# A graph-network kernel: scratch arrays on 128 lanes, node tables moved as 120 and 5 lanes, run rows counted from the fifteenth strip on

### What does this kernel compute?

```python
h = relu(layernorm(x)); x = x + L0(h)   # 3 graph convolutions: segment_sum(norm * (h @ W.T)[src], dst)
h = relu(layernorm(x)); x = x + L1(h)   # messages: mlp(concat(h[src], h[dst], edge_feat)), segment_sum, + node mlp
h = relu(layernorm(x)); x = x + L2(h)   # attention: segment_max, exp, segment_sum, tanh
h = relu(layernorm(x)); x = x + L3(h)   # mean of neighbours, two linear maps, batch norm, relu
return x
```

### Which lines change?

Four parts:

1. `F_dram` and `S_dram` get 128 x 425 rows instead of 125 x 425, and the SBUF tiles that are moved to and from them (`zeros`, `Dr`, `SO`, the broadcast rows `ROWS` and `src_32`) are moved on 128 lanes. Lanes 125 to 127 carry nothing that is used.
2. Transfers of node tables (`X`, `H`, `Y`, `NF`, the lent blocks of `CT`, `dst_runs`, `src_runs`, `out`), which stay on 125 lanes, are issued as two transfers, of lanes 0 to 119 and 120 to 124.
3. `SO` is zeroed on lanes 96 to 127 once, ahead of the chunks.
4. `count_row` is called first at strip 14 instead of strip 2, and more densely from strip 137 on, so that the fiftieth call is at strip 149 as before. The square root of the variances moves from strip 87 to strip 97.

```diff
+LANES = (slice(0, 120), slice(120, 125))
+FULL = 128
+ROWS_FROM, ROWS_DENSE = 14, 137
...
-        F_dram = nc.dram_tensor("dst_part_at_first_edge", [E, D], fp32).ap()
-        S_dram = nc.dram_tensor("running_sums", [E, D], fp32).ap()
+        F_dram = nc.dram_tensor("dst_part_at_first_edge", [FULL * T, D], fp32).ap()
+        S_dram = nc.dram_tensor("running_sums", [FULL * T, D], fp32).ap()
...
-            sp.dma_start(X[:, :, :], x.rearrange("(b p) c -> p b c", p=P)).then_inc(ld_x, 16)
+            for lanes in LANES:
+                sp.dma_start(X[lanes, :, :], x.rearrange("(b p) c -> p b c", p=P)[lanes]).then_inc(ld_x, 16)
...
                     for b in LENT_AT[i]:
-                        sp.dma_start(CT_dram[:, b, :], CT_lent[:, b, :]).then_inc(ct_stored, 16)
+                        for lanes in LANES:
+                            sp.dma_start(CT_dram[lanes, b, :], CT_lent[lanes, b, :]).then_inc(ct_stored, 16)
...
-                        sp.dma_start(F_dram.rearrange("(p j) c -> p (j c)", p=P)[:, w0:w0 + ZW], zeros[:, :]).then_inc(d_zero[t], 16)
+                        sp.dma_start(F_dram.rearrange("(p j) c -> p (j c)", p=FULL)[:, w0:w0 + ZW], zeros[:, :]).then_inc(d_zero[t], 16)
...
-                sp.dma_start(Dr[:, slot, :, :], F_runs[:, bass.ds(i * G, G), :]).then_inc(ld_d[slot], 16)
+                sp.dma_start(Dr_all[:, slot, :, :], F_runs[:, bass.ds(i * G, G), :]).then_inc(ld_d[slot], 16)
...
-                sp.dma_start(S_runs[:, bass.ds(i * G, G), :], SO[:, c % 2, :, :]).then_inc(st_s[c % 2], 16)
+                sp.dma_start(S_runs[:, bass.ds(i * G, G), :], SO_all[:, c % 2, :, :]).then_inc(st_s[c % 2], 16)
...
-            sp.dma_start(NF, NF_dram.rearrange("(b p) c -> p b c", p=P)).then_inc(nf_back, 16)
+            for lanes in LANES:
+                sp.dma_start(NF[lanes], NF_dram.rearrange("(b p) c -> p b c", p=P)[lanes]).then_inc(nf_back, 16)
...
-                sp.dma_start(out.rearrange("(b p) c -> p b c", p=P)[:, G * g:G * g + G, :], X[:, G * g:G * g + G, :]
-                             ).then_inc(stored, 16)
-            sp.wait_ge(stored, 16 * NG)
+                for lanes in LANES:
+                    sp.dma_start(out.rearrange("(b p) c -> p b c", p=P)[lanes, G * g:G * g + G, :], X[lanes, G * g:G * g + G, :]
+                                 ).then_inc(stored, 16)
+            sp.wait_ge(stored, 32 * NG)
...
+            link(dve.memset(SO_all[96:FULL], 0.0))
...
+            n_rows = 0
             for w in range(NWIN):
...
-                if w % 3 == 2 and w // 3 < 2 * B:
-                    count_row(w // 3)
-                elif w < 3 * B:
+                if n_rows < 2 * B and w >= ROWS_FROM and (w % 3 == 2 or w >= ROWS_DENSE and w % 3 == 0):
+                    count_row(n_rows)
+                    n_rows += 1
+                elif w < 3 * B and w % 3 < 2:
...
-                elif w == 87:
+                elif w == 97:
                     act.wait_ge(x_var, 1)
```

More of the change, by code:

```diff
@@ L91, in build_program @@
         Q_dram = nc.dram_tensor("dst_part", [N, D], fp32).ap()
-        F_dram = nc.dram_tensor("dst_part_at_first_edge", [E, D], fp32).ap()
-        S_dram = nc.dram_tensor("running_sums", [E, D], fp32).ap()
+        F_dram = nc.dram_tensor("dst_part_at_first_edge", [FULL * T, D], fp32).ap()
+        S_dram = nc.dram_tensor("running_sums", [FULL * T, D], fp32).ap()
         NF_dram = nc.dram_tensor("node_part", [N, D], fp32).ap()
         CT_dram = nc.dram_tensor("lent_counts", [P, B - LENT, N], fp16).ap()
[L96 to L101, removed]
+        F_runs = F_dram.rearrange("(p j) c -> p j c", p=FULL)
+        S_runs = S_dram.rearrange("(p j) c -> p j c", p=FULL)
+        CT_all = sb("counts_T", [FULL, B, NPAD], fp16)
+        CT = CT_all[0:P, :, :]
+        CT_words = CT_all[:, :, :].rearrange("p b n -> p (b n)").bitcast(fp32)
         NWORDS = B * NPAD // 2
@@ L112, in build_program @@
         WT = sb("weights", [128, 8, D], fp32)
-        ROWS = sb("node_row_params", [P, 4, D], fp32)
+        ROWS_all = sb("node_row_params", [FULL, 4, D], fp32)
+        ROWS = ROWS_all[0:P, :, :]
         node_id = sb("node_id", [P, B], fp32)
@@ L123, in build_program @@
         ecols = sb("ecols", [D, 6], fp32)
-        zeros = sb("zeros", [P, ZW], fp32)
+        zeros = sb("zeros", [FULL, ZW], fp32)
         esum = sb("esum", [D, 2, len(STAT_GROUPS)], fp32)
@@ L169, in build_program @@
         squares = take(P, G * P)
-        SO, Dr = (take(P, 2 * G * D).rearrange("p (s k c) -> p s k c", s=2, k=G) for _ in range(2))
+        SO_all, Dr_all = (take(FULL, 2 * G * D).rearrange("p (s k c) -> p s k c", s=2, k=G) for _ in range(2))
+        SO, Dr = SO_all[0:P], Dr_all[0:P]
         same = take(P, T)
@@ L191, in build_program @@
         src_idx = take(P, T).bitcast(i32)
-        NF = CT_words[:, NWORDS - B * D:].rearrange("p (b c) -> p b c", c=D)
+        NF = CT_words[0:P, NWORDS - B * D:].rearrange("p (b c) -> p b c", c=D)
         by_pe = take(D, 500)
-        src_32 = take(P, 500).bitcast(i32)
+        src_32_all = take(FULL, 500).bitcast(i32)
+        src_32 = src_32_all[0:P, :]
         src_16 = take(P, 250).bitcast(i16)
@@ L369, in _ @@
             sp.wait_ge(runs_below_sum, 1)
-            sp.dma_start(X[:, :, :], x.rearrange("(b p) c -> p b c", p=P)).then_inc(ld_x, 16)
+            for lanes in LANES:
+                sp.dma_start(X[lanes, :, :], x.rearrange("(b p) c -> p b c", p=P)[lanes]).then_inc(ld_x, 16)
             for k, row in enumerate((11, 12, 13, 4)):
-                sp.dma_start(ROWS[:, k, :], bias_rows[row:row + 1, :].to_broadcast([P, D])).then_inc(ld_p, 16)
+                sp.dma_start(ROWS_all[:, k, :], bias_rows[row:row + 1, :].to_broadcast([FULL, D])).then_inc(ld_p, 16)
             for t in range(4):
@@ L405, in _ @@
             for k in range(4):
-                sp.dma_start(ROWS[:, k, :], bias_rows[14 + k:15 + k, :].to_broadcast([P, D])).then_inc(ld_p, 16)
-            sp.dma_start(dst_sb, dst_runs).then_inc(ld_dst, 16)
+                sp.dma_start(ROWS_all[:, k, :], bias_rows[14 + k:15 + k, :].to_broadcast([FULL, D])).then_inc(ld_p, 16)
+            for lanes in LANES:
+                sp.dma_start(dst_sb[lanes], dst_runs[lanes]).then_inc(ld_dst, 16)
             sp.wait_ge(pq_ready, 1)
-            sp.dma_start(Q_dram.rearrange("(b p) c -> p b c", p=P), H).then_inc(q_stored, 16)
+            for lanes in LANES:
+                sp.dma_start(Q_dram.rearrange("(b p) c -> p b c", p=P)[lanes], H[lanes]).then_inc(q_stored, 16)
             sp.wait_ge(pq_ready, 2)
-            sp.dma_start(P_dram.rearrange("(b p) c -> p b c", p=P), Y).then_inc(p_stored, 16)
+            for lanes in LANES:
+                sp.dma_start(P_dram.rearrange("(b p) c -> p b c", p=P)[lanes], Y[lanes]).then_inc(p_stored, 16)
             sp.wait_ge(ea_ones, 1)
-            sp.dma_start(src_idx, src_runs).then_inc(ld_idx, 16)
+            for lanes in LANES:
+                sp.dma_start(src_idx[lanes], src_runs[lanes]).then_inc(ld_idx, 16)
             def load_attr(it, c):
@@ L432, in store @@
                 sp.wait_ge(s_step, i * G + G)
-                sp.dma_start(S_runs[:, bass.ds(i * G, G), :], SO[:, c % 2, :, :]).then_inc(st_s[c % 2], 16)
+                sp.dma_start(S_runs[:, bass.ds(i * G, G), :], SO_all[:, c % 2, :, :]).then_inc(st_s[c % 2], 16)
             def load_src(g):
                 reach(sp, src_read, g)
-                sp.dma_start(src_32, src_last_steps[:, bass.ds(g * (4 * P) + BY_PE * P, 4 * P)].to_broadcast([P, 4 * P])).then_inc(src_loaded, 16)
+                sp.dma_start(src_32_all, src_last_steps[:, bass.ds(g * (4 * P) + BY_PE * P, 4 * P)].to_broadcast([FULL, 4 * P])).then_inc(src_loaded, 16)
             def traffic(it, c):
@@ L453, in _ @@
             sp.wait_ge(prod_used, EDGE_PRODUCTS + 3 * NG + 1)
-            sp.dma_start(NF_dram.rearrange("(b p) c -> p b c", p=P), NF).then_inc(nf_stored, 16)
+            for lanes in LANES:
+                sp.dma_start(NF_dram.rearrange("(b p) c -> p b c", p=P)[lanes], NF[lanes]).then_inc(nf_stored, 16)
             load_dst(0, 0)
-            sp.wait_ge(nf_stored, 16)
+            sp.wait_ge(nf_stored, 32)
             load_src(0)
@@ L463, in _ @@
             sp.wait_ge(rpart_psum, NCH)
-            sp.dma_start(NF, NF_dram.rearrange("(b p) c -> p b c", p=P)).then_inc(nf_back, 16)
+            for lanes in LANES:
+                sp.dma_start(NF[lanes], NF_dram.rearrange("(b p) c -> p b c", p=P)[lanes]).then_inc(nf_back, 16)
             sp.wait_ge(node_part_done, 1)
             for b in range(2):
-                sp.dma_start(CT_lent[:, b, :], CT_dram[:, b, :]).then_inc(ct_back, 16)
+                for lanes in LANES:
+                    sp.dma_start(CT_lent[lanes, b, :], CT_dram[lanes, b, :]).then_inc(ct_back, 16)
             sp.wait_ge(layer_done, 2)
             for k, row in enumerate((18, 19, 20, 9)):
```

(48 more changed lines are left out.)

### Where does the old version spend its time?

One profiled execution on the slowest core, in us unless ns is written; L12 is line 12 of the kernel. 1 busy time (PEld: TensorE's weight loads), 2 busy tenths in 40 slices (PEclk: granted clock), 3 DMA queues, 4 the chain that ended last, 5 costly groups with the idle time before them and its releaser, 6 DMA issues.

```text
span 1725.3 us, 24977 instructions
## 1 busy us (share of the span) xinstructions
PE 1351.9 (78%) x6709; PEld 842.9 (49%) x6709; DVE 1259.4 (73%) x3812; ACT 760.4 (44%) x1398; POOL 825.8 (48%) x658
## 2 busy tenths in 40 slices
PE   5556666788999965899999999999622578788593
PEld 4233333444555555567767676677422322222352
DVE  8799999513232162689998998998578999996635
ACT  0588888443444420233333333333101679888110
POOL 2532322000000038888888888888552478888001
PEclk9798889898999975899999999999556589899797
DMA  2111111233322114344444444444311000000001
GB/s 51 35 46 45 46 46 36 85 112 115 102 96 82 43 39 112 96 123 117 118 122 119 118 119 122 120 119 122 90 55 76 0 1 1 1 0 1 3 1 28
DMA packets 103788, 119.06 MB, mean 69 GB/s; under 512 B 54124, under 2 KB 95909, under 8 KB 103710
## 3 DMA queue, kind: packets, MB, share of 16 engines
q1 hardware_dynamic: 70366, 87.98, 16.2%
q0 software_dynamic: 33344, 30.15, 8.0%
HBM read 66.11 MB, written 51.49 MB: 68 GB/s over the span
## 4 chain that ended last, share of the span: by engine, by line
DVE 38%; PE 21%; DMA 15%; issue 10%; POOL 9%; ACT 4%; SPq 2%; DVEq 1%; ACTq 0%; POOLq 0%
PE PS L1321 10%; POOL arena L548 8%; DMA arena<-src_part,counts_T 7%; DVE arena L670 7%; DVE arena L669 6%; DVE PS L1104 4%; DMA running_sums<-arena 3%; DVE arena L1125 3%; DVE arena L966 3%; PE PS L1359 2%; DMA dst_part_at_first_edge<-zeros 2%; ACT arena L1741 2%; DVE arena L952 2%; DVE arena L942 1%; POOL dst_part_at_first_edge L531 1%
## 5 line engine op out<-in xcount | busy, mean ns | idle before, releaser
L548 POOL DMA_INDIRECT arena<-src_part,counts_T x345 | 437.6, 1268 | 105.2 <-issue 77.2
L1269 PE MATMUL PS<-arena 125*125 125x500 f16 x588 | 167.9, 446 | 98.9 <-DVE arena L670 75.6
L577 POOL TENSOR_TENSOR arena<-arena 125x500 f32<-125x500 f32 (+1 forms) x175 | 196.5, 1153 | 91.3 <-ACT arena L1741 90.4
L1321 PE MATMUL PS<-counts_T,arena 125*96 125x500 f16 (+1 forms) x1050 | 218.7, 365 | 6.7 <-DVE arena L774 6.7
L1548 PE MATMUL PS<-arena 125*97 125x500 f32 (+1 forms) x350 | 179.1, 617 | 41.3 <-DVE arena L1125 35.3
L670 DVE TENSOR_SCALAR arena<-arena 125x500 f16<-125x500 int16 x588 | 206.1, 351 | 0.0
L1269 PEld LDWEIGHTS PS<-arena 125*125 125x125 bf16 x588 | 93.2, 161 | 173.6 <-issue 148.4
L1321 PEld LDWEIGHTS PS<-counts_T,arena 125*96 125x96 f16 x1050 | 120.7, 127 | 108.6 <-issue 37.8
L1711 ACT ACTIVATE arena<-arena 125x480 f32<-125x480 f32 x85 | 51.4, 605 | 270.1 <-DVE arena L990 270.0
L509 POOL DMA_INDIRECT arena<-dst_runs,row_of x50 | 88.0, 1760 | 170.3 <-ACT arena L1613 159.2
L1477 PE MATMUL PS<-arena,counts_T 125*96 125x500 f16 x380 | 151.5, 399 | 19.2 <-DVE arena L942 19.2
(11 more groups left out here) (343 smaller groups left out, 2597.5 us busy)
## 6 DMA issues: line engine op xcount, KB each, us to landing
dst_part_at_first_edge<-zeros SPq DMA_DIRECT2D x120, 166.0 KB
arena<-dst_part_at_first_edge SPq DMA_DIRECT2D x85, 234.4 KB
running_sums<-arena SPq DMA_DIRECT2D x85, 234.4 KB
arena<-src_part,counts_T POOLq DMA_INDIRECT x345, 4.5
counts_T<-src_last_steps SPq DMA_DIRECT2D x21, 244.1 KB
lent_counts<-counts_T SPq DMA_DIRECT2D x6, 762.9 KB
counts_T<-lent_counts SPq DMA_DIRECT2D x6, 762.9 KB
X<-x SPq DMA_DIRECT2D x2, 1171.9 KB
```

What stands on the lines that cost most here:

```text
L548: pool.indirect_dma_start(out=Z[:, slot, k, :], out_offset=None, in_=P_dram, in_offset=bass.IndirectOffsetOnAxis(ap=src_idx[:, i * G + k:i ...
L577: pool.tensor_tensor(v, v, dst_rows[:, k % 2, 0, 0:nn], ALU.add).then_inc(att_added, 1)
L1269: pe.matmul(PS[0:P, bass.ds(regs[j], B * W)], onehotL[:, hot(s), :], onehotR[hot(s)], start=False, stop=True, skip_group_check=True).then_ ...
L1321: last = pe.matmul(PS[0:D, 512 * (k % 2):512 * (k % 2) + nn], SPL[:, s, b, :] if isinstance(b, int) else SPL[:, s, bass.ds(b, 1), :].rearr ...
```

### What were the times without the change?

| what | value |
|---|---|
| median of 3 runs | 1722.52 us |
| the profiled execution, its own time / its span | 1727.18 us / 1725.3 us |
| busy: TensorE, VectorE, ScalarE, GpSimd | 78%, 73%, 44%, 48% |
| strips of the count matrix | about 40 to 303 us |
| graph convolutions | about 324 to 603 us |
| chunks of the message layer | about 676 to 1227 us |
| first gather of run rows, issue to landing | 39.32 to 62.08 us |
| return of the node table (1171.9 KB) | 20.59 us |
| last VectorE instruction ends | 1715.37 us |

### Did it help?

Change in run time: -1.4%.

The changed kernel took 1699.35 us (median of 4 runs, 1698.92 to 1701.30), beside 1723.86 us for the kernel before in the same comparison: ratio 0.9855, 95% interval 0.9831 to 0.9879. The profiled execution took 1699.4 us, with a span of 1697.5 us, which is 27.8 us less than the span before. The profiled execution of before, 1727.18 us, was slower than each of the four timed ones, so the differences between the two traces add up to 3.3 us more than the 24.5 us between the medians.

What follows compares the result with a forecast made beforehand. The prediction took GpSimd's gathers to bound the message chunks and only waits on slow 125-lane transfers to come back. Savings of 9, 8, 3, 5 and 5 us, less up to 1 for zeroing `SO`, sum to 29: 1693 us, range 1677 to 1709.

Steps and rivals of the forecast that it cites:

- The strips, minus 9 us: While the count matrix is built: first gather, asked for at strip 14, has landed, saving VectorE's wait behind ScalarE, 9 us.
- no new wait comes where the rows are dense: In the count matrix's strips: the denser run rows add no wait to the 9 us saved.
- The convolutions, minus 8 us: Graph convolutions: TensorE's 8.3 us wait for attribute loads queued behind zero fills on SyncE comes back, minus 8 us.
- The chunks, minus 3 us: Message chunks: bound by GpSimd's gathers, so faster loads and stores beside them give little, minus 3 us.
- The end of the message layer, minus 5 us: After the last chunk: GpSimd's waits for last stores and VectorE's for the node table shrink, together minus 5 us.
- The last store, minus 5 us: Kernel's end: the 9.9 us after the last VectorE instruction, mostly the last store, shorten by 5 us.
- The other side,: Chunks: wider transfers hinder GpSimd's gathers, 0.5 us more in each of 85, 1736 us; slower by over 0.5%: chance 0.04.

### Why was the prediction right in its direction and range, and where it missed?

The forecast was 1693 us within 1677 to 1709; 1699.35 us were measured. The main cause was named rightly: transfers that had 125 lanes got faster, and what came back was the waits of engines for them, 14.4 us in the convolutions, 6.5 us at the end of the message layer and 5.6 us at the last store (all read from the two traces, 27.8 us apart; the medians are 24.5 us apart, 1723.86 and 1699.35). One of its steps failed, and one term was mis-sized. That the sum came so near is in part luck: the 8.3 us missing in the strips and the 2.8 missing in the chunks were largely made up by 6.4 us more than forecast in the convolutions.

**The strips, minus 9 us: the step that failed.** The prediction took the first gather's 22.8 us, from 39.3 to 62.1, for a fixed time, after which ScalarE would find its row landed if it asked at strip 14 and not at strip 2. The stretch gained 0.7 us. The time wasn't fixed: GpSimd's instruction took 19.1 us when ScalarE asked early and 37.7 when it asked late, and in both kernels it ended 1.3 us after VectorE stopped making one-hots. ScalarE's wait is what makes VectorE stop, as TensorE then gets no cleared strip, so a later wait only made the gather end later. With the rows put back to strip 2 and all else left as changed, the kernel took 1700.82 us. With VectorE held back until that gather was issued, it took 1.43 us, and the kernel 1692.13 us. That the gather was the first of the program was not the reason: another one, ahead of the strips, left it at 37.5 us. The forecast that no new wait comes where the rows are dense missed too: ScalarE waited six times for a row from 281 to 300 us, 5.4 us in all, though no loss of time from it can be measured.

The Trainium skill, "SBUF — State Buffer", section "SBUF: two separate sides", says that VectorE in some modes and GpSimd share one pair of ports by an exclusive lock, held for a whole instruction, and that the loser is fully blocked while the other holds it. The trace agrees in so far as the gather stood beside VectorE's work and ended behind it. Yet one one-hot instruction takes only 0.24 or 0.33 us, and later gathers of the same kind took 1.2 to 1.7 us among one-hots as dense as these. So it is shown that VectorE's pause let this gather end; that the lock held it is not shown, nor what tells this gather from the later ones.

**The convolutions, minus 8 us: mis-sized.** The prediction counted TensorE's wait of 8.3 us for attribute loads, and 14.4 us came back. The rest is the clock: behind each of the two longer pauses, of 5.25 and 2.66 us, the granted clock stood at 0.50 for some microseconds, which is 1.2 GHz of its two levels (1.2 and 2.4), and the matmuls there took 5.8 us longer. 8.3 and 5.8 make 14.1.

It also gave the reason as zero fills ahead of attributes. That was half of it. With the scratch arrays and zero rows back on 125 lanes alone, the convolutions kept their whole gain (1701.99 us in all), and so they did with the node tables and lent blocks back on 125 lanes alone (1706.57 us). Undone alone, the scratch arrays cost 2.6 us and the node tables 7.2 by their medians (1.6 and 4.0 by their ratios; the first is within the noise), where both together with the rows are worth 24.5: the parts do not add up, because attribute loads come late only when both are slow. SyncE was held up for 13.3 us at one group of zero fills with the node tables alone slow, as for 13.7 us in the kernel before, but only before did the next groups stall as well (11.0 us for five fills, beside 5.2). In the kernel before, storing the lent blocks later and one by one gave back 5 us with no change of lanes.

**The chunks, minus 3 us.** Bound by GpSimd, as the prediction said: the gathers kept 1268 ns each, and from the first to the last they took 541.2 us before and 541.0 after. The 3 us allowed for them did not come. With the loads and stores of the chunks back on 125 lanes the pace was the same, 540.6 us.

**The end of the message layer, minus 5 us.** 1.2 us up to the last store and 5.3 us behind it, 6.5 in all. VectorE's wait of 5.6 us for the node table went, and GpSimd's of 4.3 us for the last stores shrank to 1.6. The prediction had also counted a wait of 10.4 us as one for stores. It was a wait for TensorE's last squares: the instruction behind it starts 0.09 us after them in both traces (1228.74 and 1228.65 us; 1211.93 and 1211.84), and 9.2 us of it are left. With the node tables and lent blocks alone back on 125 lanes, VectorE waited 2.5 us for its table again and 2.4 of the 5.3 us were lost; the rest was not taken apart.

**The last store, minus 5 us.** From VectorE's end to the end of the span 9.9 us became 4.3. With the node tables alone back on 125 lanes it was 10.0.

**The other side,** that wider transfers would get in the way of GpSimd's gathers, did not happen: 1268 ns for one in both kernels, and at the same line VectorE waited 48.5 us for gathered rows where it had waited 51.6.

On the width of a transfer, the rule of the Trainium skill, "DMA: Bandwidth & Descriptors", section "Why a DMA increments its semaphore by 16 and not by 1", is that a transfer uses the largest number of DMA engines, up to 16, that divides its outer dimensions: 5 for 125 lanes. An estimate from that rule is that a full queue of such transfers keeps 5/16 = 0.31 of the engines busy. The trace agrees: the share stood at 0.33 from 360 to 420 us before the change, and was 0.92 from 340 to 360 us after it, where it had been 0.36.

### What carries over to other kernels?

Where a table lies on 125 lanes, look at the busy share of the DMA engines while the queue is full; if it stands at a third, as here, try moving 128 lanes, or 120 and 5, and expect back the waits for transfers and the slow clock behind them, and nothing where another engine sets the pace. Before moving a wait, ask whether its length depends on who is waiting: here a gather ended 1.3 us after a pause that its own waiter brought about, and a pause of 2.1 us at the right place was worth 7.2 us where the whole move was worth nothing that could be measured. Undo each part alone before sharing out a gain, since two loads on one queue can each be harmless alone.

### What did the runs show of the hardware?

- The first gather that GpSimd started among VectorE's one-hots stood until 1.1 to 1.3 us after VectorE paused, 19.1 or 37.5 to 37.7 us in four kernels, whether or not another gather had run ahead of the one-hots, and took 1.43 us when VectorE waited for it. The gather right behind that one then took 1.22 us with the one-hots running.
- Wider transfers kept more DMA engines busy and moved more in the same stretch: 232 GB/s at a busy share of 0.92 from 340 to 360 us, where before it had been 100 GB/s at 0.36. Bytes per busy time are not constant (117 GB/s went with 0.33 in the next window of before), and which transfers filled each window was not compared.
- A pause of 5.25 us of TensorE was followed by matmuls at a granted clock of 0.50 and 2.5 us of lost time; one of 2.66 us, some 20 us later, was too and cost another 3.3 us. One of 0.38 us ahead of them was followed by matmuls at 1.00.
